# Recommender tower: the copy of the gathered rows one chunk earlier, and the turn of y tile 0 issued by ScalarE

### What does this kernel compute?

```python
e = stack([tbl_f[ids[:, f]] for f in range(32)], axis=1)          # 1024 x 32 x 64
x1 = relu(einsum('bhd,bmd,ohm->bod', e, e, W1) + b1)              # 128 outputs
x2 = relu(einsum('bhd,bmd,ohm->bod', x1[:, :64], e, W2) + b2)     # 128 outputs
z = sum(concat([x1[:, 64:], x2], axis=1), axis=-1)                # over the 64 d
h = relu(concat([z, dense_ctx], axis=1) @ W_top1 + b_top1)
y = relu(h @ W_top2 + b_top2) @ W_top3
```

### What does the change do?

The rows are copied in chunk 7 instead of chunk 8. The shares of gathers by chunk are laid out anew: none in chunk 6, one more in chunks 7, 8 and 11; the chunks from `MOVE_AT` on now hold 20 of the 32 gathers. At the end of chunk 7 GpSimd waits for the copy before it gathers into `land` again. The two transfers that turn y tile 0's copy go from SyncE's queue to ScalarE's, behind its three squares of that tile and ahead of the rounds of groups A and B.

```diff
--- before.py
+++ after.py
@@ -67,8 +67,8 @@
 QD = D // QUARTERS
 
 
-SHARES = (2, 2, 2, 2, 2, 2, 2, 1, 2, 1, 2, 2, 3, 2, 3, 2)
-MOVE_AT = 8
+SHARES = (2, 2, 2, 2, 2, 2, 0, 2, 3, 1, 2, 3, 2, 2, 3, 2)
+MOVE_AT = 7
 FIRST_SHARE = sum(SHARES[MOVE_AT:])
 NEG1_AT, ADD1_AT, NEG2_AT, ADD2_AT = (8, 9), (9, 10), (11, 12), (12, 13)
 PARTS_AT = {10: ((0, 0),), 12: ((0, 1),), 13: ((1, 0),), 14: ((2, 0),), 15: ((1, 1), (2, 1)),
@@ -265,23 +265,15 @@
                     sp.dma_start(xr[0:P - turn, parity, a, :], xr[turn:P, parity, 0, :]).then_inc(s_rot, 16)
                     sp.dma_start(xr[P - turn:P, parity, a, :], xr[0:turn, parity, 0, :]).then_inc(s_rot, 16)
 
-            def turn_y(c):
-                sp.wait_ge(s_ysame, c + 1)
-                sp.dma_start(yrot[0:P - TURN, :], ysame[TURN:P, :]).then_inc(s_yrot, 16)
-                sp.dma_start(yrot[P - TURN:P, :], ysame[0:TURN, :]).then_inc(s_yrot, 16)
-
             def move(t):
                 sp.wait_ge(s_gath, t * (16 * FIELDS) + 16 * FIELDS)
 
                 sp.dma_start(emb[:, :, :], land[:, :, :]).then_inc(s_emb, 16)
 
-            turn_y(0)
             for t in range(TILES):
                 for g in range(PER_TILE):
                     c = t * PER_TILE + g
                     rotate(c, g % 2)
-                    if live(c + 1):
-                        turn_y(c + 1)
                     if g == MOVE_AT and t < TILES - 1:
                         move(t + 1)
             sp.wait_ge(s_act, len(MLP))
@@ -341,6 +333,9 @@
                 rest_by_pool(c, Z)
                 rest_by_pool(c, Y)
                 rest_by_dma(c, E)
+                if now and later and g == MOVE_AT:
+                    pool.wait_ge(s_emb, (t + 1) * 16)
+                    pool.nop(nofuse=True)
                 if now and (g < MOVE_AT or later):
                     before = sum(SHARES[MOVE_AT:g]) if g >= MOVE_AT else FIRST_SHARE + sum(SHARES[:g])
                     for f in range(before, before + SHARES[g]):
@@ -589,6 +584,9 @@
                 nc.scalar.copy(ysame[:, :], y0).then_inc(s_ysame, 1)
                 for to in (raw16, p16[again16, :], p16[high16, :]):
                     nc.scalar.activation(to, y0[0:FIELDS, :], ACT.Square).then_inc(s_raw16, 1)
+                act.wait_ge(s_ysame, c + 2)
+                act.dma_start(yrot[0:P - TURN, :], ysame[TURN:P, :]).then_inc(s_yrot, 16)
+                act.dma_start(yrot[P - TURN:P, :], ysame[0:TURN, :]).then_inc(s_yrot, 16)
             if live(c):
                 round_part(c, A)
                 round_part(c, B)
```

### What did one profiled run look like?

One profiled execution on the slowest core, in us unless ns is written; L12 is line 12 of the kernel. 1 busy time (PEld: TensorE's weight loads), 2 busy tenths in 40 slices (PEclk: granted clock), 3 DMA queues, 4 the chain that ended last, 5 costly groups with the idle time before them and its releaser, 6 DMA issues.

```text
span 2230.1 us, 25461 instructions
## 1 busy us (share of the span) xinstructions
PE 2121.2 (95%) x8428; PEld 1446.2 (65%) x8428; DVE 1868.9 (84%) x1954; ACT 1639.9 (74%) x1944; POOL 1882.7 (84%) x1068
## 2 busy tenths in 40 slices
PE   0899999999999999999999999999999989999998
PEld 0566666666666666766676666666666766767675
DVE  1787889878898789997898788997889978998981
ACT  1776778768787687767787687776887767877773
POOL 7897999979989799988999799987999868777772
PEclk9999999999999999999999999999999999999999
DMA  3776877778777787777777778776877768776762
GB/s 83 174 166 165 190 180 170 165 168 191 177 170 167 169 191 173 167 165 185 182 170 166 170 179 183 167 169 165 186 179 169 170 164 185 172 168 161 168 158 43
DMA packets 135844, 372.89 MB, mean 167 GB/s; under 512 B 26977, under 2 KB 27617, under 8 KB 134690
## 3 DMA queue, kind: packets, MB, share of 16 engines
q0 software_dynamic: 49664, 226.53, 50.9%
q1 hardware_dynamic: 86050, 144.75, 20.9%
HBM read 11.51 MB, written 0.00 MB: 5 GB/s over the span
## 4 chain that ended last, share of the span: by engine, by line
PE 81%; POOL 7%; DMA 6%; issue 2%; ACT 1%; SPq 1%; DVE 1%; POOLq 0%; ACTq 0%; DVEq 0%
PE acc L422 19%; PE acc L429 18%; PE acc L423 18%; PE misc L413 17%; POOL low L319 5%; PE ybank L408 5%; DMA land<-in_tbl,idxs 2%; DMA emb<-land 2%; DMA xr<-xr 2%; POOL emb L294 1%; PE misc L483 1%; PE misc L464 1%; PE ybank L388 1%; DVE raw L652 1%; SPq L265 1%
## 5 line engine op out<-in xcount | busy, mean ns | idle before, releaser
L319 POOL TENSOR_TENSOR low<-raw,high 128x1024 fp32r<-128x1024 f32 (+1 forms) x512 | 1411.6, 2904 | 57.1 <-ACT high L570 43.8
L652 DVE TENSOR_TENSOR raw<-ybank,xr 128x1024 f32<-128x1024 f32 (+1 forms) x512 | 681.3, 1352 | 45.4 <-DMA xr<-xr 35.8
L422 PE MATMUL acc<-high,w2h 128*128 128x512 f32 x1280 | 594.6, 465 | 36.5 <-ACT high L570 36.5
L570 ACT CAST high<-raw 128x1024 fp32r<-128x1024 f32 (+1 forms) x512 | 566.2, 1149 | 13.8 <-DVE raw L652 10.4
L423 PE MATMUL acc<-high,w2l 128*128 128x512 f32 x1280 | 508.1, 397 | 0.0
L413 PE MATMUL misc<-whole,w1t 128*128 128x512 f32 x1024 | 484.1, 595 | 0.2 <-DVE whole L662 0.2
L652 DVE TENSOR_TENSOR sums<-ybank,xr 128x1536 f32<-128x1536 f32 x256 | 447.8, 1749 | 17.4 <-DMA minus<-sums 16.8
L429 PE MATMUL acc<-low,w2h 128*128 128x512 f32 x1280 | 452.7, 435 | 0.0
L568 ACT ACTIVATE minus<-sums 128x1536 fp32r<-128x1536 f32 x256 | 381.6, 1491 | 4.8 <-DVE sums L652 1.7
L575 ACT ACTIVATE xr<-misc 64x512 f32<-64x512 f32 x256 | 151.6, 592 | 307.4 <-PE misc L413 304.3
L313 POOL DMA_DIRECT2D minus<-sums x256 | 249.2, 974 | 145.7 <-PE acc L423 124.9
(11 more groups left out here) (78 smaller groups left out, 1871.5 us busy)
## 6 DMA issues: line engine op xcount, KB each, us to landing
minus<-sums POOLq DMA_DIRECT2D x256, 768.0 KB, 6.1
yrot<-ysame SPq DMA_DIRECT2D x128, 224.0 KB, 2.5
xr<-xr SPq DMA_DIRECT2D x128, 224.0 KB, 2.4
xr<-xr SPq DMA_DIRECT2D x128, 192.0 KB, 2.5
xr<-xr SPq DMA_DIRECT2D x128, 160.0 KB, 2.4
emb<-neg POOLq DMA_DIRECT2D x32, 512.0 KB, 5.5
xr<-xr SPq DMA_DIRECT2D x128, 96.0 KB, 2.4
xr<-xr SPq DMA_DIRECT2D x128, 64.0 KB, 2.4
```

The costliest lines, as they stand in the source:

```text
L319: nc.gpsimd.tensor_tensor(rest_of(k), product_of(k), round_of(k).bitcast(F32), ALU.subtract)\
L422: nc.tensor.matmul(psum, weights[:, w, :], round_of(k)[:, i, :], start=first and i == 0, stop=False)
L570: nc.scalar.copy(round_of(k), product_of(k)).then_inc(s_round[k], 1)
L652: nc.vector.tensor_tensor(product_of(k), y, x, ALU.mult).then_inc(s_product[k], 1)
```

### What were the times without the change?

| quantity | before |
|---|---|
| median of 3 runs | 2230.63 us (2230.32 to 2237.49) |
| profiled execution | 2231.9 us, its span 2230.1 us |
| mean granted TensorE clock | 0.986 |
| TensorE (PE) busy | 2121.2 us, 95% |
| GpSimd (POOL) busy | 1882.7 us, 84% |
| VectorE (DVE) busy | 1868.9 us, 84% |
| ScalarE (ACT) busy | 1639.9 us, 74% |
| ScalarE's negations waiting for the copy `emb<-land` | 60.0 us in 7 waits |
| TensorE waiting for ScalarE's round `high` | 36.5 us in 7 waits |
| SyncE's copy waiting for the gathers | 47.3 us in 7 waits |
| median from issue to landing, `yrot<-ysame` | 2.5 us |

### What was predicted before the run?

TensorE was taken to bound the kernel, stopping once in each of seven tiles. From 2230.6 us, 52 us came off for the removed chain and 8 us were added back: about 2187 us, between 2174 and 2214 us.

### What happened to the run time?

The edit saved 0.89% of the run time.

| quantity | before | after |
|---|---|---|
| median | 2232.90 us (4 runs) | 2212.37 us (4 runs, 2211.33 to 2217.83) |
| ratio to before, 95% interval | | 0.9911 [0.9885, 0.9936] |
| profiled execution, span | 2231.9 us, 2230.1 us | 2217.83 us, 2216.0 us |

The kernel became faster by 20.5 us, where 2187 us, a gain of 44 us, had been predicted; the time lies near the upper end of the range given, 2174 to 2214 us. Three parts of the page after: the span, TensorE's busy time, and the two queues of plain transfers (packets, MB, share of 16 engines).

What follows compares the result with a forecast made beforehand.

Steps and rivals of the forecast that it cites:

- the chain that the move removes: Chunks 7 to 8 of seven tiles: gathers landing, copy and ScalarE's negation in series delay TensorE; removal worth up to 52 us.
- the issues are hidden on ScalarE: Two DMA issues a chunk, 0.59 and 0.60 us, ahead of group A's round, mostly hidden under ScalarE's squares; 0.9 us free.
- The strongest way to a slower kernel that was named: Issues not hidden and waiting 0.6 us for SyncE: group A 1.8 us late, 115 us, about 2294 us; slower given 0.07.
- the turn's price was put at 0: ScalarE's two added issues a chunk: 0 in the likeliest case, 0.3 us a chunk, 38 us in all, if fully open.
- the 8 us taken off: Chunks 7 and 8: copy beside the turn and other transfers, GpSimd's three gathers perhaps late; estimated 1 us a tile.

### Why was the prediction right on the move and wrong on the turn?

**The main cause.** The change holds two edits that work against each other. Copying the gathered rows a chunk earlier (with the gathers laid out anew for it) is worth 49 us: with that alone, and the turn of y tile 0 left with SyncE, the kernel took 2184.79 us against 2233.51. Issuing the turn from ScalarE costs about 28 us of it (2212.37 - 2184.79); put into the old kernel alone it made it slower, 2265.89 us. The outcome, a gain of 20.5 us, is the difference. It lies inside the range given, 2174 to 2214 us, by luck: none of the terms that the prediction worked out holds the cost that took it there.

**Right: the chain that the move removes.** The prediction read from the chain of waits that TensorE lost 7.5 us in each of seven tiles to gathers landing, the copy and ScalarE's negation in series, 52 us in all. In the trace after, chunks 8 and 9 together are 7.5 us shorter per tile, and no negation waits for the copy. The kernel with the move alone took 2184.79 us, near the 2187 us of a sum that had the turn at 0. What the prediction did not say is that only some 5.2 us a tile were the wait itself. During the wait TensorE's granted clock fell to 0.50, 1.2 of 2.4 GHz, and the rest, an estimated 2.3 us a tile, was lost at that clock behind it. With the wait gone, the mean granted clock rose from 0.986 to 0.998; in the kernel with the turn alone moved to ScalarE, in which the wait stays, it was 0.986 again.

**Right: the issues are hidden on ScalarE.** The prediction reckoned 0.59 and 0.60 us for the two issues that ScalarE took over and expected them to run under ScalarE's squares. They took 0.53 and 0.62 us (medians), and they do run there: ScalarE's next instruction, the round of group A, begins 6.79 us after ScalarE began to write the x tile (the median, before and after), and TensorE waits for it 0.4 us in the whole run. The strongest way to a slower kernel that was named, these issues holding up ScalarE for a time of about 2294 us, did not occur.

**Wrong: the turn's price was put at 0.** This is the step that failed: the term measured about 28 us. The prediction asked only what the issuing costs ScalarE, and not where the packets stand once they have left SyncE's queue. On that queue the turn, 256 KB, stood behind the six transfers of the rotation of the x tile. On ScalarE's queue it runs beside the last of them. In two microseconds of a chunk in which an accumulating copy of the rows also runs, SyncE's queue sent 145 packets and ScalarE's 132, where SyncE's alone sent 297 with the turn put back. The two transfers are not equally urgent. VectorE waits for the rotation before two of its groups of products, X and Y, while the turn had slack (1.3 us of waits for it in all before the change). So the same bytes in about the same time, in another order, cost time. In the four chunks of a tile with accumulating copies of the rows (10, 11, 13 and 14, in which GpSimd's transfers add into `emb`), the last rotation landed 9.67 us after x was begun instead of 8.69, and the turn's last part at 9.83 instead of 9.80. VectorE's waits for rotations rose in the whole run from 35.8 to 75.8 us. The four chunks grew by 3.7 us a tile, 26 us, of which 20 went again when the turn was put back on SyncE's queue. That it is the packets for the most part, and not the issuing, was shown by moving only a quarter of the turn's bytes with the same two issues: 2188.00 us.

One thing stays open. In these chunks ScalarE also issued the turn earlier, 5.12 us after x against SyncE's 6.27 us, and no run parts the earlier moment fully from the queue of its own. Moving the two issues behind one more round, to 5.30 us and just behind the rotation's last issue, brought nothing back (2219.41 us).

The Trainium skill says in "DMA: Bandwidth & Descriptors", section "Issuing engines are not separate DMA queues", that transfers started by different engines run on the same 16 DMA engines and interleave. The trace agrees, with 145 to 132 packets. The Trainium skill has, in the same page's section "Queues, rings and completion order", each DMA engine go round the queues that have work, packet by packet. The near-even counts of these two queues agree with it. Beside an accumulating copy from GpSimd the counts in one microsecond were 66 to 6, which is no such even turn.

**Mis-sized: the 8 us taken off.** They were meant for the copy beside the turn, and for GpSimd's third gather in chunk 8. The gathers cost nothing that shows: with the old shares from chunk 7 on the kernel took 2217.75 us, no less. The copy cost 0.7 us in chunk 7 of each tile, 5 of the 8 us, and this too came with the turn's new queue: the turn then ran beside the copy, and VectorE's waits for the turn rose from 1.3 to 10.4 us, nearly all of them in chunk 7. Where SyncE issued both, the copy came behind the turn, and chunk 7 took its undisturbed 16.04 us.

### What carries over to other kernels?

The order in which one queue issues its transfers can also be their order of urgency, as it was here. Before a transfer is moved to another engine's queue to save issue time, look at what it stood behind, and at who waits for that: on a queue of its own the turn took nearly half of the packets (132 against 145) at once, from the more urgent rotation. Here this showed mostly in the four chunks of a tile with accumulating copies and in the one with the 1 MB copy, and less in the others (0.5 us in chunk 1). When a change holds two edits, measure each alone; here the faster half alone was worth more than twice the whole.

### What did the runs show of the hardware that was not expected?

Plain transfers nearly stood still while an accumulating copy from GpSimd's queue ran. In chunk 10 of the fourth tile of the kernel before, between 3.5 and 4.5 us after x was written, the DMA queues sent (packets, MB, share of 16 engines) as follows, and the rotations then on their way took the times of the lines below (KB, median us from issue to landing):

```profile
q0 software_dynamic: 66, 0.27, 107.9%
q1 hardware_dynamic: 6, 0.01, 4.3%
...
xr<-xr SPq DMA_DIRECT2D x1, 160.0 KB, 4.2
xr<-xr SPq DMA_DIRECT2D x1, 64.0 KB, 4.6
```

The median landing of these transfers over the whole run is 2.4 us. In the same microsecond of chunk 6 of that tile (960.3 to 961.3 us), where no such copy ran, SyncE's queue sent 118 packets:

```profile
q1 hardware_dynamic: 118, 0.21, 66.8%
```

What piles up behind the accumulating copy is probably the backlog in which the order of rotation and turn counts; no run left these copies out.

Also unexpected was how far ScalarE's sequencer, which issues the transfers, ran ahead of the engine itself: in the four chunks with accumulating copies, two issues written behind a round of 1.49 us left 0.2 us later than when they were written ahead of it (5.30 against 5.12 us after x). Their place in the program hardly set their time.

And a wait cost more than its own length: behind each of TensorE's seven waits for ScalarE's round in the kernel before, 5.2 us on the mean, the granted clock was 0.50 for a while, and in the second tile the matmuls of the second layer then started 0.43 us apart instead of 0.23.
